# A decoder layer on eight cores: squares of the filter paths on ScalarE with an accumulator, and a new order around the gate

**Profiler page.** One profiled execution on the slowest core, in us unless ns is written; L12 is line 12 of the kernel. 1 busy time (PEld: TensorE's weight loads), 2 busy tenths in 40 slices (PEclk: granted clock), 3 DMA queues, 4 the chain that ended last, 5 costly groups with the idle time before them and its releaser, 6 DMA issues.

```text
span 171.9 us, 4560 instructions; the slowest of 8 cores (166.1 to 171.9 us)
## 1 busy us (share of the span) xinstructions
PE 149.6 (87%) x2010; PEld 120.3 (70%) x2010; DVE 80.2 (47%) x208; ACT 68.7 (40%) x129; POOL 53.5 (31%) x51
## 2 busy tenths in 40 slices
PE   7799999798738995999998999858869999899990
PEld 5349754677626994989876799634446799899970
DVE  1049688968802702024479228375264306043343
ACT  3037133965528920200302486413276483154420
POOL 5032897990049998990030000000020000000000
PEclk9998589999985555555699999999999999999997
DMA  5799999408995093006699999500000000000001
GB/s 99 213 302 344 339 262 186 113 10 252 244 288 212 4 343 149 4 4 165 181 286 265 303 326 307 187 6 0 0 8 0 0 0 4 0 0 0 4 0 61
DMA packets 9986, 23.49 MB, mean 137 GB/s; under 512 B 1549, under 2 KB 7758, under 8 KB 9166
## 3 DMA queue, kind: packets, MB, share of 16 engines
q1 hardware_dynamic: 8574, 22.01, 43.0%
q10 hardware_dynamic: 1392, 1.18, 2.8%
HBM read 22.14 MB, written 0.26 MB: 130 GB/s over the span
## 4 chain that ended last, share of the span: by engine, by line
PE 80%; ACT 6%; issue 5%; DMA 4%; DVE 3%; SPq 0%; DVEq 0%
PE psum L1141 7%; PE psum L1192 6%; PE psum L696 6%; PE psum L1119 6%; PE psum L800 5%; PE psum L907 5%; PE psum L753 4%; DMA arena<-in_xT_dram 4%; PE psum L817 3%; PE psum L1200 3%; PE psum L685 3%; PE psum L1004 2%; PE psum L1064 2%; PE psum L767 2%; PE psum L725 2%
## 5 line engine op out<-in xcount | busy, mean ns | idle before, releaser
L408 POOL TENSOR_TENSOR arena<-arena 128x512 f32<-128x512 f32 x35 | 43.8, 1275 | 17.7 <-DMA arena<-in_gW_dram 16.8
L452 ACT ACT_TABLE_LOAD x12 | 15.4, 1283 | 2.5 <-issue 2.3
L753 PE MATMUL psum<-arena 128*80 128x128 f32 x64 | 9.9, 300 | 4.2 <-issue 3.7
L685 PE MATMUL psum<-arena 128*128 128x256 f32 x42 | 12.4, 449 | 1.2 <-DVE arena L1206 1.2
L1119 PE MATMUL psum<-arena 128*128 128x512 f32 (+1 forms) x32 | 12.0, 515 | 1.4 <-ACT arena L609 1.4
L696 PE MATMUL psum<-arena 128*128 128x512 f32 (+1 forms) x24 | 11.5, 613 | 1.4 <-DMA arena<-in_xT_dram 1.4
L439 POOL TENSOR_TENSOR arena<-arena 128x512 f32<-128x512 f32 x1 | 1.3, 1272 | 35.3 <-PE psum L1101 35.3
L1141 PE MATMUL psum<-arena 128*128 128x128 f32 (+1 forms) x104 | 12.2, 276 | 0.0
L1141 PEld LDWEIGHTS psum<-arena 128*128 128x128 f32 (+1 forms) x104 | 11.8, 192 | 0.3 <-ACT arena L641 0.3
L489 ACT ACTIVATE arena<-psum 80x512 f32<-80x512 f32 x16 | 9.0, 601 | 7.1 <-PE psum L753 7.0
L753 PEld LDWEIGHTS psum<-arena 128*80 128x80 f32 x64 | 7.2, 127 | 6.6 <-issue 4.4
(11 more groups left out here) (201 smaller groups left out, 264.7 us busy)
## 6 DMA issues: line engine op xcount, KB each, us to landing
arena<-in_gW_dram SPq DMA_DIRECT2D x5, 2048.0 KB, 14.6
arena<-in_taps_dram SPq DMA_DIRECT2D x2, 960.0 KB, 27.5
arena<-in_ctxT_dram SPq DMA_DIRECT2D x1, 1601.0 KB, 16.4
arena<-in_ctx_dram SPq DMA_DIRECT2D x1, 1536.0 KB
arena<-in_wgT_dram SPq DMA_DIRECT2D x1, 768.0 KB, 17.6
arena<-in_wuT_dram SPq DMA_DIRECT2D x1, 768.0 KB, 18.7
arena<-in_wdT_dram SPq DMA_DIRECT2D x1, 768.0 KB, 20.9
arena<-in_xT_dram SPq DMA_DIRECT2D x2, 256.0 KB, 6.1
```

Source lines behind the costliest of these rows:

```text
L408: pool.tensor_tensor(y, x, sl(w1_raw, 0, P, r0 + (n + i) * HF, (1, HF)), ALU.add).then_inc(w1_add, 1)
L452: act.activation(scratch[:, i:i + 1], scratch[:, 0:1], function)
L685: pe.matmul(bank(into, 0, P, 0, (1, 2 * P)), warm[:, 0:P], warm, start=True, stop=True, skip_group_check=True)
L753: last = pe.transpose(bank(WIN_BANK[w], 0, WIN, i * P, (1, P)), sl(vT, 0, P, ct * W + first, (1, WIN)), ident)
```

**Starting point.**

| what | value |
|---|---|
| time, median of two runs (lowest, highest) | 176.21 us (174.04, 178.38) |
| the profiled execution: its own time; span of its slowest core (core 0) | 173.74 us; 171.9 us |
| spans of the eight cores | 166.1 to 171.9 us |
| granted TensorE clock of core 0, mean; from 80 to 85 us; from 85 to 160 us | 0.875; 0.55; 1.00 |
| TensorE (PE), VectorE (DVE), ScalarE (ACT) busy | 87%, 47%, 40% |
| PE busy from 90 to 95, 95 to 100, 105 to 110, 110 to 115 us | 4.31, 4.92, 5.00, 3.01 us |
| ScalarE's copy of the weight sums (L566) | 93.49 to 94.09 us |
| the last four products of the hidden tokens (L1004), behind that copy | 94.14 to 95.27 us |
| last state copy; last outputs of the delta rule on VectorE (L1419) | 89.02; 91.58 to 92.06 us |
| VectorE's last product of the first tile's normalised mixture (L1527) | 109.66 to 110.09 us |

**Reference program.**

```python
def _stats(t):                                   # per token, head and path, over DV = 64
    m = jnp.mean(t, -1, keepdims=True)
    v = jnp.mean(t * t, -1, keepdims=True)
    a = jnp.mean(jnp.abs(t), -1, keepdims=True)
    nrm = jnp.sqrt(jnp.sum(t * t, -1, keepdims=True))
    s = jnp.concatenate([jnp.broadcast_to(x, t.shape) for x in (m, v, a, nrm)], -1)
    return s.reshape(t.shape[0], t.shape[1], -1)

# in _forward, with H = 4 heads, P = 5 paths, L = 512 tokens, D = 256
delta_path = jnp.transpose(o_d, (0, 2, 1, 3))    # from the chunkwise delta rule, a chain of states
paths = jnp.stack([_dwconv(v, fir_s).reshape(b, Ln, H, DV), _dwconv(v, fir_m).reshape(b, Ln, H, DV),
                   _dwconv(v, fir_l).reshape(b, Ln, H, DV), delta_path, v.reshape(b, Ln, H, DV)], axis=3)
stats_flat = jnp.concatenate([_stats(paths[..., p, :]) for p in range(P)], -1)
gate_in = jnp.concatenate([hs, stats_flat], -1)
logits = jax.nn.gelu(gate_in @ gW1 + gb1, approximate=False) @ gW2 + gb2
logits = logits.reshape(b, Ln, H, P)
tau = jax.nn.softplus(log_tau) + 0.5
probs = jax.nn.softmax(logits / tau[:, None], -1)
eps = jax.nn.sigmoid(eps_logit) * 0.2
probs = probs * (1.0 - jnp.sum(eps, -1, keepdims=True)) + eps
o = jnp.einsum('blhp,blhpd->blhd', probs, paths)
o = o * jax.lax.rsqrt(jnp.mean(o * o, -1, keepdims=True) + 1e-05) * norm_w
return o.reshape(b, Ln, D) @ Wo

# the whole: batch 4, context of 1601 tokens, feed-forward with int32 weights times 1/127
x = _layernorm(x + _L0_attn_ref(x, ...))
x = _layernorm(x + _L0_xattn_ref(ctx_1024, ctx_1024, x, ...))
x = _layernorm(x + _L0_ffn_ref(x, w_gate, w_up, w_down))
```

**Change tried.** ScalarE no longer squares all filter paths in one instruction for VectorE to add up in two. It squares each of the 24 groups (two tiles, four heads, three filters; 64 columns each) by itself and adds up the columns with `accum_out`, straight into the statistics. One `sum_statistics(2)` moves from behind most of the hidden tokens' products to between the local outputs and the state outputs, so it stands inside the chain of states. `keep_warm` ahead of the turned statistics (four products) goes, and the one ahead of the turned mixture falls from eight products to five. On VectorE, the sums of the first delta tile come ahead of the second tile's filter sums, and `keep_outputs(1)` comes between those. ScalarE converts the gate weights of the feed-forward part after it has copied the first turned mixture, instead of before it squares the mixture.

```diff
--- before.py
+++ after.py
@@ -54,7 +54,7 @@
 FCH = 16
 FGROUPS = DV // FCH
 
-FILL = {"statistics": 4, "turned statistics": 1, "mixture": 8, "x1": 2}
+FILL = {"turned statistics": 1, "mixture": 5, "x1": 2}
 
 
 def sl(buf, p0, n, off, *dims):
@@ -209,7 +209,7 @@
         sq_ready, stat_sum, sqrt_st, st_mm, statsT_ready = (
             sem("sq_ready"), sem("stat_sum"), sem("sqrt_st"), sem("st_mm"), sem("statsT_ready"))
 
-        SQ_V, SQ_FIR, SQ_O, ALL_SUMS = 1, 2, 2, 3 + 6 * TQ
+        SQ_V, SQ_O, ALL_SUMS = 1, 1, 3 + 6 * TQ
         hid_mm, hid_act, lg_mm = sem("hid_mm"), sem("hid_act"), sem("lg_mm")
         gate_step, exp_done = sem("gate_step"), sem("exp_done")
         mix_step, mixed, mix_sq, mix_ss, mix_root, mix_inv, mix_done = (
@@ -558,7 +558,14 @@
             send_fir(act, 1)
 
             act.wait_ge(fir_sent, 16 * TQ * H)
-            act.activation(sq_fir, path(None, 0, NF), ACT.Square).then_inc(sq_ready, 1)
+
+            for t in range(TQ):
+                for i in range(H * NF):
+                    h, f = divmod(i, NF)
+                    x = t * PT + h * PH + f * DV
+                    last = act.activation(sl(sq_fir, 0, P, (t * H * NF + i) * DV, (1, DV)), paths[:, x:x + DV], ACT.Square,
+                                          accum_out=st[:, t * P + h * 32 + f * NSTAT + 1:t * P + h * 32 + f * NSTAT + 2])
+                last.then_inc(stat_sum, 1)
             for t in range(TQ):
                 act.wait_ge(o_ready, 2 * (t + 1))
                 act.activation(sq_o[:, t * D:(t + 1) * D], path(t, DELTA, 1), ACT.Square).then_inc(sq_ready, 1)
@@ -614,10 +621,10 @@
                 act.wait_ge(int_in[i], 16)
                 act.activation(w, w.bitcast(I32), ACT.Copy, scale=1.0 / 127.0).then_inc(int_done, 1)
 
-            scale_weights(0, w_g)
             square_mix(0)
             root_mix(0)
             keep_turned(0, on_mm, ON_BANK, onT, on_kept)
+            scale_weights(0, w_g)
             root_ln(0)
             keep_turned(0, x1T_mm, X1T_BANK, x1T, x1T_kept)
             keep_qk(0)
@@ -1025,17 +1032,15 @@
             pe.wait_ge(q_less_ready, 2)
             outputs_local(4)
             outputs_local(5).then_inc(o_local_mm, 1)
+            sum_statistics(2)
             outputs_state(4)
             outputs_state(5)
             next_state(6)
             sum_statistics(2)
             outputs_state(6)
             outputs_state(7)
-            hidden_tokens((HM - 1) * CT)
-            sum_statistics(2)
-            hidden_tokens(CT)
-
-            keep_warm(6, FILL["statistics"])
+            hidden_tokens(HM * CT)
+
             pe.wait_ge(stat_sum, ALL_SUMS)
             pe.wait_ge(sqrt_st, 1)
             for t in range(TQ):
@@ -1362,12 +1367,6 @@
                 dve.wait_ge(fir_sent, 16 * TQ * H)
                 dve.tensor_reduce(st_of(0, NF, 2 if absolute else 0, t), path(t, 0, NF), AX.X, ALU.add,
                                   apply_absolute_value=absolute).then_inc(stat_sum, 1)
-
-            def fir_squares(t):
-                dve.wait_ge(sq_ready, SQ_FIR)
-                n = H * NF * DV
-                dve.tensor_reduce(st_of(0, NF, 1, t), sl(y_k, 0, P, t * n, (NF * DV, H), (DV, NF), (1, DV)), AX.X, ALU.add
-                                  ).then_inc(stat_sum, 1)
 
             dve.wait_ge(made, ST_SET)
             dve.wait_ge(v_own, 1)
@@ -1451,12 +1450,10 @@
             keep_outputs(0)
             fir_sum(0, True)
             keep_state(7)
+            delta_sums(0)
             fir_sum(1, False)
+            keep_outputs(1)
             fir_sum(1, True)
-            delta_sums(0)
-            keep_outputs(1)
-            fir_squares(0)
-            fir_squares(1)
             delta_squares(0)
             delta_sums(1)
             delta_squares(1)
```

**Outcome.** Run time went down by 2.6%.

| | before | after |
|---|---|---|
| time, median (lowest, highest) | 176.35 us (174.04, 178.38), 10 runs | 171.61 us (170.32, 185.97), 11 runs |
| ratio after/before, 95% interval | | 0.974 [0.967, 0.981] |
| profiled execution: own time; span of its slowest core | 173.74 us; 171.9 us (core 0) | 171.61 us; 169.8 us (core 1) |
| mean span of all eight cores in it | 169.5 us | 166.8 us |
| PE, DVE, ACT busy on the slowest core | 149.6, 80.2, 68.7 us | 145.5, 78.6, 72.8 us |

2.6% faster, about 4.6 us. The interval runs from 1.9 to 3.3%: a gain is clear, a gain above 2% is not.

What follows compares the result with a forecast made beforehand. Two joints, at the statistics and the mixture, set the end, with ScalarE becoming the limit at the first. Gains of 0.7 and 1.3 us sum to 2.0 off 174.0 to 176.2: 173.2 us expected, range 170.8 to 176.0.

Steps and rivals of the forecast that it cites:

- the condition: On ScalarE: over 2% faster only if its pairs of square and accumulator read overlap far more than assumed; chance 0.15.
- a delay of about 1 us for the weight sums: In the chain of states: the weight sums there delay the states by about 1 us, covered by VectorE's saved sums.
- the second joint: At the turned mixture: moved conversion starts squares about 1.25 us earlier, five fills end at 108.9; gain 1.3 us.
- the term for ScalarE's 24 squares: On ScalarE before the statistics: each square 0.25 us plus a read of 0.203, up to 10.9 us, less if neighbours overlap.
- the first joint: Where TensorE turns the statistics: removing fills gives 1.6 us, ScalarE spends most; gain 0.1 to 1.5, likely 0.7 us.
- the granted clock: On TensorE near 94 us: without fills it waits about 2 us and its clock falls from 1.00 to 0.55; unlikely.
- the 181 us: Whole kernel if the clock falls: some 10 us of TensorE's work take nearly twice as long, giving about 181 us.

**Why the direction and the time held, and what was mis-sized.**

**The main cause.** The change took 2.2 us out of the first stretch, between ScalarE's first filter square and the copy of the turned statistics (11.4 to 9.2 us, means of the profiled cores that had the full clock in it), and 1.24 us out of the second, from there to the first residual (15.04 to 13.80 us on every core). Together that is 3.4 us of the 4.6 measured (ratio 0.974, interval 0.967 to 0.981). In the second stretch three of eight fill products (`keep_warm`) ahead of the turned mixture went, and so did a weight conversion of 1.48 us that ScalarE did before it squared the mixture. In the first stretch the four fill products ahead of the turned statistics had to go and the sums of squares had to leave VectorE, both at once. With only the squares moved to ScalarE, the kernel took 177.27 us beside 177.6 for the kernel before, and the stretch stayed at 11.0 to 11.6 us on five of eight cores, because TensorE's queue with its 1.73 us of fills ended last. With everything of the change but the squares, it took 10.8 to 11.5 us on the four best cores, because VectorE's two sums (1.72 us) ended last, and the ratio to before was 0.999 [0.993, 1.006]. The weight sums in the chain of states help as well: the last hidden products ended 8.56 us after the first square with them there (all fills back) and 9.33 with them in the old place (only the squares moved). From these two cores I estimate that 0.4 us of the 2.2 are theirs: 9.33 us and 0.3 for the turning make 9.6, and 9.2 was measured. Neither they nor the new order on VectorE was run alone.

**Where the 2.2 us come from.** VectorE lost 1.81 us of sums, and 1.06 us of weight sums now stand in the chain of states that it follows: the root of the statistics starts 0.9 us sooner after the first square (9.24 before, 8.34 after, means over the cores at full clock). And from the start of that root to the copy of the turned statistics it took 2.13 us before and 0.87 now, since TensorE no longer works off fills: 1.26 us.

**The time as a whole.** The forecast added up to a gain of 2.0 us, put the time before between 174.0 and 176.2, and gave 173.2 us as the likeliest time (range 170.8 to 176.0), with a chance of 0.76 for a result within 2% and 0.15 for more. It came out at 171.61 us, 2.6% faster with an interval from 1.9 to 3.3%. The direction and the range held, but the gain was 4.6 us, over twice the sum. Part of why the time came out near is that its base was put low: 173.2 lies 3.0 us below the 176.2 of before, not 2.0. For more than 2% the forecast had named the condition, that ScalarE's pairs of square and accumulator read overlap far more than it assumed, and that is what happened.

**Right: the two places on the chain of waits that would shorten.** The forecast named the joint at the statistics (TensorE turns them) and the one at the mixture (TensorE turns it), and both stretches around them became shorter. It had a delay of about 1 us for the weight sums in the chain of states, which VectorE's saved sums would cover; they cost 1.06 us there and were covered.

**Right: the second joint.** Forecast 1.3 us from three fills fewer and the conversion moved into a wait, measured 1.24. On core 1 of the changed kernel ScalarE squares the mixture at 103.27 instead of behind the 1.48 us conversion, the fifth fill ends at 105.19 and the mixture is ready at 105.15; the conversion runs from 105.95 to 107.43 in ScalarE's wait, and the layer norm's root at 108.49 still waited 1.06 us for VectorE. With this joint undone in the changed kernel, the stretch went back to 15.04 us on six cores; on two it took 15.6 and 15.8, since the conversion had to wait for its weights and the square behind it with it.

**Wrong: the term for ScalarE's 24 squares, and with it the gain at the first joint (0.7 us forecast, 2.2 measured).** The sum took 0.25 us for a square and 0.203 for its accumulator read, one after the other, up to 10.9 us, and concluded that ScalarE would be the limit and spend most of the gain. The durations were right (0.24 and 0.19 us), but adding them was not: a pair takes 0.24 us, all 24 took 5.74, and ScalarE idled 1.26 us before the root (core 1). VectorE was the limit there instead. The trace of the kernel before had shown the overlap at the very instruction from which the 0.203 was taken (timeline of core 0):

```profile
...
127.90 1.60 ACT L634 ACTIVATE arena<-psum,arena 128x1601 f32<-128x1601 f32 x1
129.38 0.21 ACT L634 ACTIVATION_READ_ACCUMULATOR arena<-psum,arena 128x1 f32 x1
129.47 1.49 ACT L615 ACTIVATE arena<-arena 128x1536 f32<-128x1536 int32 x1
...
```

The wide instruction lasts until 129.50, the read begins before that, and the next instruction begins at 129.47: the read added nothing between its two neighbours. The Trainium skill, page "ScalarE: Activation LUTs", section "What ACT_TABLE_LOAD costs", has ACTIVATEs with immediates at 186 ns plus 0.833 ns a column, back-to-back ones overlapping by about 93 ns. The trace agrees, with 0.24 us for 64 columns and starts 0.09 us ahead of the predecessor's end, for the accumulator read as well. ScalarE's four Gelu instructions of 476 ns each overlap by half of that, 0.045 us: they fill 1.77 us, not 1.90. With twice the squares, 11.6 us of pairs and so close to the forecast's 10.9, ScalarE did end last, the stretch took 15.25 us on most cores, and the kernel took 178.25 us beside 177.6 for the kernel before. The forecast also erred a second time, the other way: it measured its slow pairs against the 13.7 us that the slowest core needed, which had the low clock for about 1 us at its start, and not against the 11.4 us of the others. By its own terms (10.9 us of pairs, 0.8 for two squares of the delta path, 0.6 for the copy of the weight sums, 1.1 for the last hidden products) and 0.4 for the transposes, 13.8 us, the joint would have lost time on seven of eight cores. So on those seven the foretold gain did not follow from its own price of a pair, and that the direction came true at this joint is in part luck.

**Half right: the granted clock.** The forecast feared that with fills dropped TensorE would wait about 2 us and its clock fall from 1.00, and held this unlikely, since core 0 had idled as long between 110 and 115 us and kept its clock. In the changed kernel TensorE waited only 0.4 us at the statistics, and no core had a low clock between the first square and the first residual. But the reason given was wrong: it rested on one core. On cores 2, 3, 4 and 7 of the same profiled execution, with the same waits behind the first mixture, the clock did fall there, for 3.4 to 6.8 us. And with the sums back on VectorE and the fills still gone, TensorE waited 2.1 us at the statistics, and five of eight cores lost 1.2 to 1.7 us in the next stretch to a clock of 1.2 GHz, while three kept 2.4 GHz behind the same wait. The Trainium skill, page "TensorE: Matmul & The Clock Gate", Part 1, says that the throttled state is the default and activity releases it. The trace agrees in part: at this place the clock fell behind a TensorE that had idled 2.1 us, on five cores; it does not show why three kept it. The cost was far below the 181 us that the forecast named for a fall, because the low clock lasted 2.9 to 3.4 us, not some 10.

**The granted clock did not win the time either.** Per core and execution the time at the lower clock was 32.3 us before and 31.6 after (twice one minus the mean clock, times the span; 10 and 7 executions), worth at most 0.4 us.

**Open.** The two stretches make 3.4 us; the ratio makes 4.6, and its interval 3.4 to 5.8. The mean span of the eight cores fell by 4.2 us, but its value before (170.35) was taken beside the experiments, where the kernel before was 0.6 to 1.3 us slower; in the two profiled executions it fell by 2.7. With the second joint alone undone, 2.7 us of mean span went where the stretch explains 1.24, and the lower clock at most 0.8 more. So up to about 1 us of the total is not placed, and a share of the clock in it is not excluded. In the profiled executions the stretch from the first residual to the first exponentials took 18.5 us or more, with 6.8 us of low clock in it, on five cores of eight after the change and on one before, a loss of 0.6 us on average over what follows the first residual, which makes the remainder larger. Dropped fills alone do not bring this: with the same fills dropped and the sums of squares on VectorE it was no core of eight. The code ahead of the first square did not change, and how much clock each core has there varies from execution to execution.

**What to carry to other kernels.**

Before adding up an instruction and its follower, look in the same trace for that pair with a neighbour behind it: their span against the sum of their durations gives the overlap, and it decided here whether an engine became the limit or had 1.3 us to spare. Before calling a clock drop unlikely, look at the same wait on all eight cores. Where two engines end at nearly the same point, moving work off one gains nothing until the other is shortened too (0.1 us for the squares alone, 0.3 for all but the squares, 2.2 together), so price a change by the later of the two ends, for each part and for all of them. Fill products on the chain cost their full time and pay only while the wait behind them is long: taking out four gained 1.3 us where 0.4 us of waiting remained; where 2.1 us remained, the clock fell on five of eight cores. Whether fills would have prevented that was not run.

**What the runs showed of the hardware.**

A pair of a 64-column square and its accumulator read on ScalarE costs 0.24 us in a row of such pairs, no more than the square's own duration, though the read shows 0.19 us more. With the sums of squares on VectorE and no fills, TensorE waited 2.1 us for the root of the statistics on every core; its granted clock was then at its lower level for 2.9 to 3.4 us on five of the eight and stayed up on three. Behind a wait of 0.2 to 0.4 us, in the changed kernel, it fell on none. With every square done twice, TensorE waited 5.0 to 6.0 us on seven cores, whose clock fell, and 3.0 us on core 3, whose clock stayed at 1.00. So the length of one wait did not decide it by itself. On core 2, which waited 6.0 us, the next four records of hidden products took 2.07 us instead of 1.13. The windows of that core (stretch, its length, busy us of PE, PEld, DVE, ACT and POOL, granted clock, DMA share, GB/s) have the clock at 0.77 in the stretch of the wait and at 0.50 behind it:

```profile
...
89.00:93.00 4.00, 0.14 (x1) 0.14 (x1) 0.95 (x3) 3.81 (x26) 0.00 (x0) 0.77 0.96 313
93.00:96.00 3.00, 3.00 (x8) 2.15 (x9) 0.88 (x3) 1.76 (x3) 0.00 (x0) 0.50 0.99 328
...
```
